# A three-stream plan dealt anew: one-hots compared a unit earlier, two pauses in the node stream

### Which function is being tuned?

```python
x = x + _L1_gnn_ref(_layernorm(x), edge_index, ...)   # attention over edges, then a feed-forward net
x = x + _L1_ffn_ref(_layernorm(x)[None], ...)[0]      # 8 experts, mixed by a softmax

# of _L1_gnn_ref
e = leaky_relu(a_src[src] + a_dst[dst])      # the maximum per target is taken out, then exp
agg = segment_sum(h[src] * alpha, dst)       # sums over the edges of a node
out = layer_norm(agg + xn @ W_res + bias)
return out + gelu_tanh(out @ ffn_w1 + ffn_b1) @ ffn_w2 + ffn_b2

# of _L1_ffn_ref, for each of 8 experts e
h = relu(bn1(x @ W1[e] + b1[e]))
h = relu(bn2(h @ W2[e] + b2[e]))
y += softmax(mean(x) @ Wr + br)[e] * (h @ Wo[e] + bo[e])
```

### What was edited?

`rowhot` is VectorE's compare that makes the turned one-hots of a unit of edges (128x512, from a row of target numbers fetched by DMA); `factors` is the TensorE step that reads them one unit later. It stood behind the `tile` step and worked one unit ahead (i + 1); it now stands directly behind `weigh` and works two units ahead (i + 2), with unit 1 done before the loop. The two buffers and the fetch two units further on stay. In the node stream, `turn_rows` (of a group's first half) and `prepare` step 1 (the turning of the experts' inputs) get a smaller cost and a `pause` behind them, and `needed_by` lets a pause bring in the followers `rows_lo` and `xrows_lo`. The operations of each engine stay the same in number and shape.

```diff
@@ edge_stream
     put(("rowhot", 0), 0.0)
     put(("row", RO), 0.0)
+    put(("rowhot", 1), 0.0)
+    put(("row", RO + 1), 0.0)
     put(("self", 0), 0.0)
     put(("factors", 0), 0.6)
     for i in range(NJ + 1):
...
             put(("weight", i), 0.4)
             put(("weigh", i), 1.2)
+            if i + 2 < NJ:
+                put(("rowhot", i + 2), 0.5)
+                if i + 2 + RO < NJ:
+                    put(("row", i + 2 + RO), 0.0)
         late = waiting[:1]
         for t in late:
             put(("tile", t), 1.3)
             if t + 1 < NT:
                 put(("shift", t + 1), 0.0)
         del waiting[:1]
-        if i + 1 < NJ:
-            put(("rowhot", i + 1), 0.5)
-            if i + 1 + RO < NJ:
-                put(("row", i + 1 + RO), 0.0)
         if i:
             put(("sum", i - 1), 1.2)
@@ node_stream
     yield ("rows", h), 1.2, ()
-    yield ("turn_rows", h), 3.0, (("rows_lo", h),)
+    yield ("turn_rows", h), 1.8, (("rows_lo", h),)
+    yield ("pause", g), 1.4, ()
...
-    for s, cost in enumerate((1.7, 2.5, 1.5, 1.2, 1.5, 1.0, 1.0)):
+    for s, cost in enumerate((1.7, 1.8, 1.5, 1.2, 1.5, 1.0, 1.0)):
         if s == 4:
             yield ("pause", g), 1.2, ()
         yield ("prepare", g, s), cost, late.get(s, ())
+        if s == 1:
+            yield ("pause", g), 1.2, ()
@@ needed_by
     if step == "pause":
-        return late[0] == "share"
+        return late[0] in ("rows_lo", "xrows_lo", "share")
```

### What does the profiler show before the change?

One profiled execution on the slowest core, in us unless ns is written; L12 is line 12 of the kernel. 1 busy time (PEld: TensorE's weight loads), 2 busy tenths in 40 slices (PEclk: granted clock), 3 DMA queues, 4 the chain that ended last, 5 costly groups with the idle time before them and its releaser, 6 DMA issues.

```text
span 3260.2 us, 51607 instructions
## 1 busy us (share of the span) xinstructions
PE 2776.3 (85%) x17241; PEld 2466.3 (76%) x17241; DVE 2176.0 (67%) x5133; ACT 1533.2 (47%) x2928; POOL 1744.5 (54%) x1691
## 2 busy tenths in 40 slices
PE   8468888888888866747889999898999989899998
PEld 7357777777777756746878888787888878788887
DVE  9534555555555575656777878878787787877654
ACT  6113332333333333523555656565565656566565
POOL 0477777777777716277654545445554555543000
PEclk9989999999999986956889999999999999999999
DMA  3656666666666502775876767767676776866534
GB/s 99 191 176 194 193 191 197 189 192 196 190 189 196 180 5 89 226 221 172 271 235 194 234 198 232 231 201 233 200 237 208 224 229 202 245 197 214 153 112 142
DMA packets 369270, 625.86 MB, mean 192 GB/s; under 512 B 86045, under 2 KB 237599, under 8 KB 368995
## 3 DMA queue, kind: packets, MB, share of 16 engines
q1 hardware_dynamic: 290659, 407.24, 39.1%
q0 software_dynamic: 75168, 211.78, 23.1%
q10 hardware_dynamic: 3168, 3.42, 0.3%
HBM read 508.86 MB, written 113.37 MB: 191 GB/s over the span
## 4 chain that ended last, share of the span: by engine, by line
PE 36%; DVE 12%; issue 5%; ACT 4%; POOL 3%; DMA 1%; SPq 0%; DVEq 0%; ACTq 0%
PE PB L116 27%; POOL G L2086 3%; PE PB L2142 2%; PE PB L2115 2%; PE PB L2117 2%; DVE G L2428 2%; DVE XR L2596 2%; DVE WGl L2434 2%; PE PB L2130 1%; DVE H1l L2584 1%; ACT TFm L2353 1%; ACT WGh L2280 1%; PE PB L2177 1%; DVE AR L2466 1%; DVE AR L2464 0%
## 5 line engine op out<-in xcount | busy, mean ns | idle before, releaser
L2086 POOL DMA_INDIRECT G<-tab,SRCL x784 | 874.2, 1115 | 787.7 <-DVE WGl L2434 570.2
L899 POOL DMA_INDIRECT G<-tab,SRCL x782 | 771.5, 987 | 262.0 <-issue 247.2
L2353 ACT ACTIVATE TFm<-PB,BIA,SCL 128x512 f32<-128x512 f32 (+1 forms) x416 | 312.6, 752 | 337.5 <-PE PB L116 313.7
L931 PE MATMUL PB<-G,OR 128*128 128x257 f32 x782 | 263.5, 421 | 122.4 <-DMA G<-tab,SRCL 104.0
L116 PE MATMUL PB<-H1h,MW 128*128 128x512 f32 (+1 forms) x832 | 299.3, 404 | 39.5 <-DVE YTMl L2535 26.2
L2280 ACT CAST WGh<-G 128x1056 fp32r<-128x1056 f32 x196 | 210.2, 1073 | 251.7 <-DVE G L2428 251.0
L116 PE MATMUL PB<-MW,H2h 128*128 128x256 f32 x1568 | 298.6, 288 | 12.1 <-DVE H2l L2584 12.0
L116 PE MATMUL PB<-YTMh,MW 128*128 128x512 f32 (+1 forms) x832 | 292.0, 400 | 0.6 <-ACT TF L2318 0.6
L931 PEld LDWEIGHTS PB<-G,OR 128*128 128x128 f32 x782 | 134.0, 203 | 167.8 <-DMA G<-tab,SRCL 139.0
L2434 DVE TENSOR_TENSOR WGl<-G,WGh 128x1056 fp32r<-128x1056 f32 x196 | 245.9, 1254 | 21.9 <-ACT WGh L2280 21.0
L116 PEld LDWEIGHTS PB<-MW,H2h 128*128 128x128 f32 x1568 | 246.2, 192 | 18.5 <-DVE H2l L2584 13.9
(11 more groups left out here) (345 smaller groups left out, 7753.0 us busy)
## 6 DMA issues: line engine op xcount, KB each, us to landing
MW<-msplit SPq DMA_DIRECT2D x312, 512.0 KB, 4.3
ord<-OR SPq DMA_DIRECT2D x392, 128.0 KB
OR<-ord SPq DMA_DIRECT2D x196, 256.0 KB, 4.0
ROW<-relrow SPq DMA_DIRECT2D x196, 128.0 KB, 3.9
G<-tab,SRCL POOLq DMA_INDIRECT x1566
msplit<-FWs SPq DMA_DIRECT2D x68, 256.0 KB
tab<-ACC SPq DMA_DIRECT2D x7, 896.0 KB, 7.4
resd<-RSG SPq DMA_DIRECT2D x49, 128.0 KB, 2.3
```

Source lines behind the costliest of these rows:

```text
L899: po.indirect_dma_start(b.G[:, u % RU, q, 0:256], None, c.tab0, bass.IndirectOffsetOnAxis(ap=c.SRCL[:, 2 * u + q:2 * u + q + 1].bitcast(U3 ...
L931: pe.matmul(PB[w % 2][:, 0:257], b.OR[:, u % RH, 0, :], b.G[:, u % RU, 0, :], start=first, stop=False)
L2086: po.indirect_dma_start(b.G[:, j % RP, u, :], None, c.tab1, bass.IndirectOffsetOnAxis(ap=c.SRCL[:, 4 * j + u:4 * j + u + 1].bitcast(U32), ...
L2353: a.activation(b.TM[:, m, 0:n], PB[of][:, 0:n], ACT.Relu, bias=b.BIA[:, l, q:q + 1], scale=b.SCL[:, l, q:q + 1]).then_inc(relu, 1)
```

### How fast was the old version?

| what | before |
|---|---|
| median of 3 runs | 3258.86 us (3255.14 to 3263.82) |
| profiled execution, its own time | 3261.88 us |
| its span | 3260.2 us |
| TensorE (PE) busy | 2776.3 us, 85% |
| VectorE (DVE) busy | 2176.0 us, 67% |
| ScalarE (ACT) busy | 1533.2 us, 47% |
| GpSimd (POOL) busy | 1744.5 us, 54% |

### What was predicted before the run?

TensorE was taken to set the pace. Savings of 15 + 12 + 7 = 34 us in the steady part and 7 us early made 41 us; less 10 given back, 31 us, giving 3228 us, range 3203 to 3255.

### Did it help?

Change in run time: -1.6%.

The kernel takes 3205.3 us (median of 10 runs, 3193.69 to 3211.65) against 3257.49 us before (median of 10 runs, 3240.56 to 3263.82): a ratio of 0.9837, 95% interval 0.9817 to 0.9856, some 52 us less. 3228 us was forecast.

The account below looks back on a forecast made before the run.

Parts of the forecast that it names:

- three waits that were to pay: TensorE's waits for the experts' inputs' low halves, the turned one-hots and the turned rows' low halves: 25.0, 16.3 and 10.8 us.
- The experts' inputs, sized at 12 us: TensorE's 25.0 us wait for a PSUM bank the turning still holds; about half was to go, 12 us.
- The one-hots, sized at 15 us from 1750 us on and 7 us ahead of that: TensorE's wait for turned one-hots, 16.3 us in 26 waits, nearly vanishes; a third of the earlier 20.5 us also goes.
- the premise that a TensorE wait in this order is mostly lost time: All engines follow one planned order and TensorE sets the pace, so its waits were counted as mostly lost time.
- The rows, sized at 7 us: TensorE's 10.8 us wait for the low halves of the turned rows was to lose about two thirds, 7 us.
- The 10 us given back: Taken off the 41 us, since the order is dealt anew and bank and hidden-layer waits land elsewhere.
- The forecast's way to the slower side: Earlier subtractions and compares push back the experts' own low halves and additions in VectorE's queue: about 3272 us; slower, 0.14.

### Why was the prediction right in its direction, and wrong in its parts?

The forecast was 3228 us, 31 us less, with a range of 3203 to 3255 us; the time was 3205.3 us, 52 us less, within the range by some 2 us. That it lies there is luck as far as the sum goes: of the three waits that were to pay, only one did. Its term was sized at 12 us where it alone gives 67, and the terms of the other two, 22 and 7 us, brought nothing.

**What the gain is.** The main cause is VectorE's earlier subtraction for the low halves of the experts' inputs, with a little more room behind the turning of these inputs. With the pause behind the turning of these inputs as the only edit the kernel took 3189.0 us against 3255.8, all of the gain and more. Before, TensorE's next expert layer wanted a PSUM bank that this subtraction still held, and the subtraction stood in VectorE's queue behind the edges' work: 12 waits, 26.2 us, up to 3.9 us. With the pause alone they are 5.7 us.

**The experts' inputs, sized at 12 us.** The forecast took half of the wait's 25.0 us from 1750 us on for saved, at one us of time for one us of wait. The wait fell by 16.1 us there in the changed kernel, somewhat more than half. The step that failed is the price: behind such a wait TensorE was granted half its clock while fully busy (0.51 in the 3.3 us behind a wait of 3.85 us), so a wait costs again after it has ended. With the pause alone the waits of the last stage, moved ones included, fell by 33 us and the busy time of the same matmuls by 41 us. Filling the wait with 44.6 us of matmuls whose results nobody needs, 19 us more than the wait itself, left the time as it was (3251.7 against 3253.7 us); the other matmuls then took 24.5 us less, and no dip of the clock was left at the filled place from 1750 us on. So it is the idleness in this wait that brings its dips.

The clock and span that every run recorded say the same without the traces. At two levels, one half the other, twice the missing share of the clock times the span is the time at half clock. Over the whole kernel its median is about 481 us in 7 runs before (468 to 515) and about 418 us in 4 runs with that pause alone (413 to 422).

The Trainium skill's page "TensorE: Matmul & The Clock Gate", in its section "HAM oscillation — how this bites in real kernels", works out what throttled time costs as that time times one half. The traces of before and after agree: 63.3 us less at half clock is 31.7 us by that rule, and TensorE's busy time fell by 30.4 us. One trace does not: with the one-hots' part alone 34.9 us more at half clock went with only 7.0 us more of busy time.

**Place or spacing.** Neither alone explains it. The subtraction moved with every other step in place gave 22 us; the extra room with the subtraction in its old place gave 19 us; both together 67 us. The traces show how far each clears the dips: half-clock time from 1750 us on is 61.4 us before, 47.8 with the place, 71.7 with the room, and none with both. They also show a part of why both are needed. Without the room VectorE came to the moved subtraction before ScalarE had the high half ready, stood still for it 7.1 us in 7 places, and 14.2 us of TensorE's wait stayed; with the room it never stood there, and 5.7 us stayed. The room alone leaves that wait as it was (27.7 us) and shortens waits elsewhere, 197.3 to 181.4 us in all. That this makes up the whole remainder of some 26 us is not shown. Both pauses with the subtractions left in place gave 17 us, so the gain is not the respacing of the streams as such.

**The one-hots, sized at 15 us from 1750 us on and 7 us ahead of that.** The forecast said that TensorE's wait for them would nearly vanish, and it did (36.8 us to none). That this would save time was wrong, and with it the premise that a TensorE wait in this order is mostly lost time: with the one-hots' part alone the kernel is slower by 22 us, at 3278.3 us. The wait was one for VectorE's progress through its queue. TensorE, no longer held there, came earlier to VectorE's other results, and the waits for the low halves of edges, experts' inputs and hidden layers grew by 37 us (79.9 to 116.8 us), that for the experts' inputs to as much as 4.4 us at a time. With them grew the time at half clock, in that trace from 240.3 to 275.2 us, and over the whole kernel to about 540 us in the median of 4 runs (517 to 551), against the 481 us of before.

With the compare two units ahead but at its old place in the unit the waits moved in the same way, 200.6 us in all against 197.3, and yet the kernel was 11 us faster (3245.4 against 3256.6 us), with 213.3 us at half clock. So the compare's place among VectorE's steps is worth more than the wait it removes; why the one place brings more dips than the other is not shown. In the full change this part adds nothing that shows: the ratio to before is 0.9837 with it and 0.9814 with the pauses alone, and their intervals overlap.

**The rows, sized at 7 us.** The wait for the low halves of the turned rows went nearly entirely, 15.9 to 0.8 us. It brought no time: 3194.0 us with both pauses, 3189.0 us with the experts' pause alone. In their traces all waits are 7 us less with both, and TensorE's busy time is 15 us more.

**The 10 us given back.** Of the 41 us summed, 10 were given back for waits that land elsewhere, as a discount on the sum. In fact they took all of the one-hots' part. The total came out in the range because one term was far too small while the others were worth nothing. The forecast's way to the slower side, earlier compares and subtractions that push VectorE's other low halves back to a time of about 3272 us, is close to what the one-hots' part does alone, and not to what the earlier subtractions do.

### What carries over to other kernels?

A wait between two engines that walk in-order queues is worth removing only if the awaited engine gets ahead by it; otherwise it can reappear at the next result, as 37 us did here, and the sum of all waits tells so where a single row does not. Look first at the few long waits of a TensorE that is otherwise dense, and read the granted clock right behind each: here 35 us of waits less went with 65 us of span less between the two profiled executions. When a follower releases a buffer that the next step of another stream wants, place it by that release and not by its own reader, and see that its own inputs are ready there.

### What did the runs show of the hardware that was not expected?

Idle time of TensorE was paid again as lower clock: a wait of 3.85 us was followed by 3.3 us at 0.51, with matmuls of 512 columns at 0.63 us in place of 0.39.

The 32 filler matmuls of 128 columns, each with its own load of weights, took 3.7 us at a time, 0.116 us from one to the next. Matmuls of 264 columns with their loads stand 0.12 us apart in the same trace, so half the columns did not make them quicker. In the trace of before, matmuls of 8 and 16 columns with their loads stand 0.11 us apart:

```profile
1632.72 0.28 PE L2115 MATMUL PB<-WGh,OR 128*128 128x264 f32 x1
1632.84 0.29 PE L2117 MATMUL PB<-WGl,OR 128*128 128x264 f32 x1
1632.97 1.78 PE L2240 MATMUL PB<-identr 128*128 128x128 f32 x15
```

```profile
2362.05 0.26 PE L2206 MATMUL PB<-WRr,YTMh 128*128 128x16 f32 x1
2362.16 0.25 PE L2208 MATMUL PB<-WRr,YTMl 128*128 128x8 f32 x1
2362.27 0.26 PE L2206 MATMUL PB<-WRr,YTMh 128*128 128x16 f32 x1
```
